# Storing a token's residual row with its mean and inverse deviation, and normalising it after the gather

## The chip, the cores and the metric

The kernel runs on one core of a Trainium2 chip. The metric is the device time of one execution in microseconds (us); of several runs the median is given. The engines are named as in the profile: PE is TensorE's matmul (PEld its weight load), DVE is VectorE, ACT is ScalarE, POOL is GpSimd, SP is SyncE, which here only issues DMAs.

## The reference

One layer of a gated cross-attention block on 32 sequences of 128 tokens, 256 wide, in float32: attention, then a feed-forward part in which each token goes to one of 14 experts. What the change touches is the second normalisation.

```python
x = x + tanh(g_xattn[0]) * attention(layernorm(x), ctx)      # 16 heads, causal mask
h = layernorm(x)                                             # (x - mean) / sqrt(var + 1e-5)
logits = h @ router_w                                        # 14 experts
e = argmax(logits); weight = softmax(logits)[e]
x = x + tanh(g_ffn[0]) * weight * (gelu(h @ w1[e] + b1[e]) @ w2[e] + b2[e])
```

So the expert part needs two things of every token: its normalised row `h`, for the first matmul, and its residual row `x`, to which the result is added.

## The kernel before

**Two stages.** In the attention stage a batch is one sequence of 128 tokens. A software pipeline runs over 32 batches; each engine has its own program, `step(t)`, that works on several batches at different points (`t.back(3)` is the batch whose scores are made in this step, `t.back(5)` the one whose rows are normalised). In the expert stage tokens are grouped by expert into 45 tiles ("slots") of 128 tokens. A slot's tokens are gathered from a table in HBM, `token_rows`, and results are scattered to the output.

**The row table.** A row of `token_rows` has `ROW = 2 * D` = 512 floats: the normalised row in the first 256, the residual row in the last 256. For batch `h` DVE makes the residual row (`residual`, L1017), its statistics (`row_stats` L1101, `row_moments` L1107), POOL the inverse deviation (L503, L508), and DVE the normalised row (`normed_rows`, L995 called from L1111). Only then does SP store the tile `rows` (256 KB) to the table: `store` at L389 waits for `h_ready`, which the normalisation signals. DVE's order in `step` is written by hand: `normed_rows` stands between the copy `transposed_probs(b, 1)` (L989) and the reciprocal of the softmax sums (L1038), which waits for ScalarE's last exponential.

**The expert stage.** Slot `s` uses ring place `r = s % 5`. POOL gathers 128 rows of 2 KB into `g_rows[:, r]` (`fetch`, L533; it may refill a place when `start_out` of the slot five earlier has read it, `base_ready`). PE transposes the normalised half (`up_in`, L1300) as soon as the gather has landed; DVE copies the result out of PSUM (`up`, L954); PE multiplies with `w1` (`up`, L1313, 16 matmuls); ACT applies gelu (L743); PE multiplies with `w2` (`down`, L1322, 8 matmuls). DVE's `start_out` copies the tokens' names and weights (L959) and forms the residual half plus the weighted bias (L963); its `result` adds the expert's output (L970); POOL scatters the sum to the output (`store`, L542). In the steady loop PE's order for slot `s` is the transposes of slot `s + 2`, the first matmul of slot `s + 1`, the second matmul of slot `s`; DVE's is `start_out(s)`, `up(s + 2)`, `result(s)`.

**Between the stages** (about 287 to 352 us of the span) an order written out by hand on every engine runs the first ten slots among the last batches. The first ten slots gather from batches 0 to 23 alone (`early_rows`). The names that a gather needs are loaded by SP (`load_names`), for slots 10 and up only after POOL has scattered the names of the last batch (L512). ACT issues the load of slot `s + 5`'s first weights (642 KB) after `base_ready` of slot `s` (`expert_in`, L747), and the gelu of slot `s + 1` stands behind that wait.

Of the kernel before, what the change touches and what calls it, by code (L numbers as in the profile page):

```python
# [30 lines left out]
ROW = 2 * D  # L31
# [93 lines left out]
def flamingo_kernel(nc, x, ctxt, gates, wq, wk, wv, wd, wd_turned, bqk, bv, bd, bd_column, rw, w1b, w2, consts, out):  # L125
# [5 lines left out]
    with ExitStack() as ctx:  # L131
# [51 lines left out]
        moments2 = sb("moments2", [P, 4, 2])  # L183
        rstd2 = sb("rstd2", [P, 4, 2])
# [43 lines left out]
        wd_turned_sb = g_rows[:, 3, :].rearrange("p (c n) -> p c n", c=DC)  # L228
        bd_spread = g_rows[:, 4, 0:D].rearrange("p (c n) -> p c n", c=DC)
        ones = g_rows[:, 4, D:D + P]  # L230
        g_xt = sb("g_xt", [P, 3, DC, P])
        hid_t = sb("hid_t", [P, 3, FC, P])
        g_out = sb("g_out", [P, R, D])
# [96 lines left out]
        h_ready = sem("h_ready")  # L330
# [21 lines left out]
        fetch_named = sem("fetch_named")  # L352
        gx_transposed = sem("gx_transposed")
# [14 lines left out]
        def _(sp):  # L368
# [103 lines left out]
        def _(pool):  # L472
# [5 lines left out]
            idle_row = g_out[:, 0:2, :].rearrange("p r d -> p (r d)")  # L478
# [22 lines left out]
            def guarded(b, var, rs, counter):  # L501

                pool.tensor_scalar(rs[:, b.slot, 0:1], var, EPS, None, ALU.add).then_inc(counter, 1)  # L503

            def inverse_std(b, rs, counter, done_):

                hold(counter, b.n + 1)
                pool.tensor_tensor(rs[:, b.slot, 1:2], rs[:, b.slot, 0:1], half[:, :], ALU.pow).then_inc(done_, 1)  # L508
# [56 lines left out]
            def row_scale(h):  # L565

                hold(moments2_ready, h.n + 1)
                guarded(h, moments2[:, h.slot, 1:2], rstd2, rstd2_step)
                inverse_std(h, rstd2, rstd2_step, rstd2_ready)
# [11 lines left out]
            def centre(h):  # L581

                pool.tensor_scalar(from_mean[:, 1, :], rw_sum[:, :], moments2[:, h.slot, 0:1], None,
                                   ALU.mult).then_inc(centre_ready, 1)

            def finish_logits(h):
# [8 lines left out]
                pool.tensor_scalar(logits[:, h.slot, :], centred[:, :], rstd2[:, h.slot, 1:2], None,  # L595
# [12 lines left out]
            def step(t):  # L608
# [8 lines left out]
                if h.ok():  # L617
                    hold(moments2_ready, h.n + 1)
                    guarded(h, moments2[:, h.slot, 1:2], rstd2, rstd2_step)
                if a1.ok():  # L620
                    hold(moments_ready, a1.n + 1)
                    guarded(a1, moments[:, a1.slot, 1:2], rstd, rstd_step)
                if h.ok():
                    centre(h)
                if a1.ok():
                    inverse_std(a1, rstd, rstd_step, rstd_ready)
# [1015 lines left out]
```

## Time and profile before

| | |
|---|---|
| median of 3 runs | 492.26 us (491.57 to 493.03) |
| the profiled execution | 491.36 us |
| its span, from the first to the last instruction | 489.5 us |
| mean granted TensorE clock | 0.995 |
| busy: PE, DVE, POOL, ACT | 465.3, 345.0, 317.0, 311.7 us |
| DMA traffic | 73.05 MB, mean 149 GB/s |
| DVE, normalising the rows of a batch (L995, `rows`) | 32 instructions, 402 ns each |
| SP, storing `rows` | 32 DMAs of 256 KB |
| POOL, gathering `g_rows` | 45 indirect DMAs |

The span is the time that the trace covers; 1.86 us of the profiled execution lie outside it. "Busy" sums the time in which an engine executed an instruction. A number in brackets at the end of a timeline row is the time that the engine had been idle before the instruction, and what ended the idle time.

### The profile page before, as it was taken

Reading aid. Unit: us, or ns where it says so; the run is one execution under the profiler, and the core shown is the slowest. Engines: PE = TensorE matmul, PEld = TensorE weight load, DVE = VectorE, ACT = ScalarE, POOL = GpSimd, SP = SyncE. Lnnn points to the kernel's source line nnn. Section 1 sums busy time; section 2 is a strip of 40 time slices with the busy share of each in tenths; the row PEclk is TensorE's granted clock in tenths of the full one; section 3 lists DMA queues with packets and bytes.
Section 4 is the critical chain, followed back from the end, with each engine's and each line's share of the span. In section 5 each row is a group of like instructions: output and inputs, shape, how many; then the busy total and the mean of one; then the engine's idle time right before and its main releaser. Section 6 shows DMA issues by size and latency. Waiting matters only on the chain.

```text
span 489.5 us, 17018 instructions
## 1 busy us (share of the span) xinstructions
PE 465.3 (95%) x4854; PEld 406.8 (83%) x4855; DVE 345.0 (70%) x1108; ACT 311.7 (64%) x1450; POOL 317.0 (65%) x686
## 2 busy tenths in 40 slices
PE   3999999999999999999999998989999999999991
PEld 3888888888888888888888887879899999999991
DVE  2778999999999999999999997654344334334431
ACT  1689899889898898898898897342222332233230
POOL 5385577786776777777777776685655555655621
PEclk9999999999999999999999999999999999999997
DMA  7274565312312212212211157598988888978810
GB/s 235 53 244 152 166 184 172 73 52 57 74 45 62 66 43 72 57 50 78 44 56 55 29 168 218 157 241 281 306 260 277 271 273 268 295 262 263 265 44 1
DMA packets 37904, 73.05 MB, mean 149 GB/s; under 512 B 12761, under 2 KB 21471, under 8 KB 37856
## 3 DMA queue, kind: packets, MB, share of 16 engines
q1 hardware_dynamic: 24752, 32.13, 23.2%
q10 hardware_dynamic: 6048, 23.54, 15.1%
q0 software_dynamic: 7056, 16.79, 11.2%
q8 instruction: 24, 0.39, 0.4%
q14 instruction: 24, 0.20, 0.2%
HBM read 59.06 MB, written 15.07 MB: 151 GB/s over the span
## 4 chain that ended last, share of the span: by engine, by line
PE 75%; ACT 7%; DVE 5%; DMA 4%; issue 3%; POOL 2%; ACTq 0%; POOLq 0%; DVEq 0%
PE bank L1322 14%; PE bank L1313 14%; PE bank L1422 10%; PE bank L1353 10%; ACT arena L759 7%; PE bank L1412 5%; PE bank L1489 5%; PE bank L1345 5%; PE bank L1361 4%; DMA g_rows<-token_rows,fetch_idx 3%; PE bank L1300 2%; PE bank L1408 2%; DVE negmax L981 2%; PE bank L1340 2%; PE bank L1402 1%
## 5 line engine op out<-in xcount | busy, mean ns | idle before, releaser
L759 ACT ACTIVATE arena<-bank,negmax 128x128 f32<-128x128 f32 x512 | 179.2, 400 | 13.5 <-DVE negmax L981 13.5
L743 ACT ACTIVATE hid_t<-bank,w_ring 128x128 f32<-128x128 f32 x180 | 51.2, 368 | 114.6 <-PE bank L1313 90.6
L759 ACT ACTIVATION_READ_ACCUMULATOR arena<-bank,negmax 128x1 f32 x512 | 123.4, 241 | 0.0
L981 DVE TENSOR_REDUCE negmax<-bank 128x4 f32<-128x512 f32 x128 | 84.6, 682 | 8.2 <-PE bank L1345 7.3
L1313 PE MATMUL bank<-g_xt,w_ring 128*128 128x128 f32 x720 | 87.9, 275 | 0.4 <-DVE g_xt L954 0.4
L1322 PE MATMUL bank<-W,hid_t 128*128 x360 | 85.5, 381 | 1.4 <-ACT hid_t L743 0.7
L1313 PEld LDWEIGHTS bank<-g_xt,w_ring 128*128 128x128 f32 x720 | 84.6, 192 | 1.4 <-issue 1.0
L970 DVE SCALAR_TENSOR_TENSOR g_out<-bank,g_name,g_out 128x256 f32<-128x256 f32 x45 | 21.8, 484 | 86.2 <-PE bank L1322 86.2
L1353 PE MATMUL bank<-C,arena 128*128 128x128 f32 x512 | 78.5, 276 | 2.4 <-ACT arena L759 1.8
L1422 PE MATMUL bank<-arena 128*128 128x128 f32 x512 | 72.8, 286 | 7.4 <-DMA arena<-wk 6.4
L1422 PEld LDWEIGHTS bank<-arena 128*128 128x128 f32 x512 | 63.8, 196 | 13.9 <-issue 7.7
L1322 PEld LDWEIGHTS bank<-W,hid_t 128*128 128x128 f32 x360 | 65.0, 190 | 9.4 <-issue 2.2
L1353 PEld LDWEIGHTS bank<-C,arena 128*128 128x128 f32 x512 | 60.1, 141 | 13.1 <-ACT arena L759 3.5
L542 POOL DMA_INDIRECT out<-g_out,g_name x45 | 44.8, 996 | 35.3 <-DVE g_out L963 16.0
L533 POOL DMA_INDIRECT g_rows<-token_rows,fetch_idx x45 | 45.5, 1012 | 31.2 <-POOL fetch_idx L531 28.2
L767 ACT ACTIVATE arena<-bank 128x512 f32<-128x512 f32 x64 | 40.8, 638 | 23.0 <-PE bank L1353 22.9
L512 POOL DMA_INDIRECT token_names<-name,pos x32 | 34.5, 1078 | 15.7 <-issue 13.0
L989 DVE COPY arena<-bank 128x512 f32<-128x512 f32 x64 | 43.7, 682 | 1.1 <-PE bank L1353 0.7
L559 POOL COPY arena<-rinv 128x128 f32<-128x128 f32 x64 | 17.1, 292 | 40.4 <-DVE rinv L1038 40.0
L521 POOL TENSOR_TENSOR arena<-arena,C 128x256 f32<-128x256 f32 x64 | 37.6, 605 | 1.9 <-ACT arena L785 1.9
L1412 PE MATMUL bank<-arena 128*128 128x270 f32 x128 | 37.1, 411 | 0.0
L508 POOL TENSOR_TENSOR rstd<-rstd,half 128x1 f32<-128x1 f32 x64 | 35.2, 558 | 0.6
(149 smaller groups left out, 765.9 us busy)
## 6 DMA issues: line engine op xcount, KB each, us to landing
w_ring<-w1b ACTq DMA_DIRECT2D x35, 642.0 KB, 5.0
token_rows<-rows SPq DMA_DIRECT2D x32, 256.0 KB, 3.7
W<-w SPq DMA_DIRECT2D x14, 512.0 KB, 5.6
w_ring<-w1b SPq DMA_DIRECT2D x10, 642.0 KB, 7.5
arena<-x SPq DMA_DIRECT2D x32, 128.0 KB, 2.0
arena<-ctxt SPq DMA_DIRECT2D x31, 128.0 KB, 3.1
slot_names<-token_names SPq DMA_DIRECT2D x45, 1.0 KB
g_rows<-token_rows,fetch_idx POOLq DMA_INDIRECT x45, 5.2
```

Source lines behind the costliest of these rows:

```text
L533: pool.indirect_dma_start(out=g_rows[:, r, :], out_offset=None, in_=source, in_offset=bass.IndirectOffsetOnAxis(ap=fetch_idx[:, r:r + 1], ...
L542: pool.indirect_dma_start(out=out_rows, out_offset=bass.IndirectOffsetOnAxis(ap=g_name[:, r, 0:1], axis=0), in_=g_out[:, r, :], in_offset= ...
L743: ins = act.activation(hid_t[:, RING[k], ch, :], hid_bank[k][:, ch * P:(ch + 1) * P], ACT.Gelu, bias=w_ring[:, k, B1_AT + ch:B1_AT + ch + 1])
L759: ins = act.activation(probs[:, q, v, :], bank[q][:, v * P:(v + 1) * P], ACT.Exp, bias=negmax[:, b.par, h:h + 1], accum_out=rsum[:, b.par, ...
L767: act.activation(probs_t[:, q, :, :].rearrange("p v s -> p (v s)"), bank[4 + q % 2][:, :], ACT.Copy).then_inc(probs_t_scalar, 1)
L981: dve.tensor_reduce(negmax[:, b.par, q * HQ:(q + 1) * HQ], bank[q][:, :].rearrange("p (v k) -> p v k", v=HQ), axis=AX_X, op=ALU.max, negat ...
L989: dve.tensor_copy(probs_t[:, q, :, :].rearrange("p v s -> p (v s)"), bank[4 + q % 2][:, :]).then_inc(probs_t_vector, 1)
L1313: ins = pe.matmul(hid_bank[r][:, f * P:(f + 1) * P], w_ring[:, r, at:at + P], g_xt[:, RING[r], ch, :], start=(ch == 0), stop=(ch == DC - 1))
L1322: ins = pe.matmul(y_bank[r][:, 0:D], hid_t[:, RING[r], ch, :], W2[:, bass.ds(ex, 1), ch, :].rearrange("p e n -> p (e n)"), start=(ch == 0) ...
L1353: ins = pe.transpose(bank[4 + q % 2][:, v * P:(v + 1) * P], probs[:, q, v, :], ident)
L1412: ins = pe.matmul(at[:, 0:WIDE], attn_t[:, ch * P:(ch + 1) * P], wd_sb[:, ch, :], start=(ch == 0), stop=(ch == DC - 1))
L1422: ins = pe.matmul(bank[6][:, at + half_ * P:at + (half_ + 1) * P], w[:, ch, half_ * P:(half_ + 1) * P], src[:, ch, :], start=(ch == 0), st ...
```

## The change

A stored row becomes the residual row, its mean and its inverse deviation: 258 floats (1,032 bytes) instead of 512 (2,048 bytes). DVE's `bn_aggr` writes the mean and the variance straight behind the residual row, and POOL overwrites the variance by the inverse deviation. The normalisation of each batch (`normed_rows`, 32 instructions) goes, and SP's store waits for POOL's inverse deviation (`rstd2_ready`) instead of for DVE. In the expert stage DVE normalises each gathered tile into a new ring `g_xn` of three places (`norm`, 45 instructions), and PE's transposes wait for that (`gx_normed`) instead of for the gather. In the steady loop `norm(s + 3)` stands between `up(s + 2)` and `result(s)`; in the hand-written order each `norm` has a place of its own, and from slot 7 to slot 12 it stands just ahead of `result(s - 3)`. Three weight tiles of the start move from `g_rows` to `hid_t`, since `g_rows` is now too small for them.

```diff
-ROW = 2 * D
+ROW = D + 2
+MEAN = D
+RSTD = D + 1
...
-                hold(h_ready, b.n + 1)
+                hold(rstd2_ready, b.n + 1)
                 sp.dma_start(token_rows[bass.ds(b.n * P, P), :], rows[:, b.slot, :]).then_inc(row_stored[b.slot], 16)
...
+            def norm(r, s, rnd):
+
+                dve.wait_ge(rows_fetched[r], rnd * 16 + 16)
+                wait(dve, gx_transposed, s - 1)
+                dve.tensor_scalar(g_xn[:, RING[r], :], g_rows[:, r, 0:D], g_rows[:, r, MEAN:RSTD], g_rows[:, r, RSTD:ROW],
+                                  ALU.subtract, ALU.mult).then_inc(gx_normed, 1)
...
-            def slot(k, s, rnd, ahead=True):
+            def slot(k, s, rnd, left=R):
                 start_out(k, s, rnd)
-                if ahead:
+                if left > 2:
                     up((k + 2) % R, s + 2)
+                if left > 3:
+                    norm((k + 3) % R, s + 3, rnd + (k + 3) // R)
                 result(k, s)
...
-                if h.ok():
-                    normed_rows(h)
                 if b.ok():
                     reciprocal(b)
...
             maxima(last, 2)
+            norm(0, 0, 0)
             normalise(batch(30))
...
             transposed_probs(last, 0)
+            norm(1, 1, 0)
             residual(batch(30), bank[7])
...
             reciprocal(last)
-            normed_rows(batch(29))
             finish_logits(batch(29))
...
             row_moments(batch(30))
+            norm(2, 2, 0)
             up(2, 2)
...
             normalise(last)
-            normed_rows(batch(30))
             finish_logits(batch(30))
...
             result(0, 0)
+            norm(3, 3, 0)
             close_route(batch(29), 32)
             finish_logits(last)
             up(3, 3)
             start_out(1, 1, 0)
             choose(last)
+            norm(4, 4, 0)
             result(1, 1)
-            normed_rows(last)
             up(4, 4)
...
             remaining_tiles()
+            norm(0, 5, 1)
             result(2, 2)
...
             result(3, 3)
+            norm(1, 6, 1)
             start_out(4, 4, 0)
             up(1, 6)
             for s in range(4, EARLY):
+                norm((s + 3) % R, s + 3, (s + 3) // R)
                 result(s % R, s)
...
             def up_in(r, s, rnd, at=bank[3]):
 
-                pe.wait_ge(rows_fetched[r], rnd * 16 + 16)
+                pe.wait_ge(gx_normed, s + 1)
...
-                    ins = pe.transpose(at[:, ch * P:(ch + 1) * P], g_rows[:, r, ch * P:(ch + 1) * P], ident)
+                    ins = pe.transpose(at[:, ch * P:(ch + 1) * P], g_xn[:, RING[r], ch * P:(ch + 1) * P], ident)
```

## Rows read from the trace of the kernel before

**Rows 1.** Busy time by stretch (us, instructions), then granted clock, DMA share, GB/s

```profile
core 0: us, PE busy (x) PEld busy (x) DVE busy (x) ACT busy (x) POOL busy (x), PEclk, DMA share, GB/s
60.00:150.00 90.00, 89.75 (x1142) 76.26 (x1141) 84.78 (x277) 79.51 (x395) 67.00 (x171) 1.00 0.37 95
240.00:287.00 47.00, 46.55 (x604) 39.34 (x605) 44.28 (x153) 40.35 (x199) 34.42 (x91) 1.00 0.20 63
287.00:352.00 65.00, 59.47 (x522) 51.94 (x519) 40.13 (x150) 32.00 (x126) 44.51 (x77) 1.00 0.80 232
352.00:478.00 126.00, 126.00 (x876) 117.39 (x876) 47.60 (x132) 38.78 (x136) 69.10 (x93) 1.00 0.78 247
```

**Rows 2.** Instructions grouped by line and shape: busy us, mean ns | idle before

```profile
L995 DVE TENSOR_SCALAR arena<-arena,moments,rstd 128x256 f32<-128x256 f32 x32 | 21.4, 670 | 2.0 <-POOL rstd L508 2.0
...
L995 DVE TENSOR_SCALAR rows<-rows,moments,rstd 128x256 f32<-128x256 f32 x32 | 12.9, 402 | 0.0
...
L1038 DVE RECIPROCAL rinv<-rsum 128x16 f32<-128x16 f32 x32 | 8.1, 252 | 5.0 <-ACT arena L759 4.7
```

**Rows 3.** DVE's timeline in an ordinary batch (start, duration, instruction, idle before)

```profile
185.40 0.25 DVE L1038 RECIPROCAL rinv<-rsum 128x16 f32<-128x16 f32 x1 [0.19 <-ACT arena L759]
```

**Rows 4.** DVE and PE timeline around the step that also makes the first table

```profile
267.11 0.40 DVE L995 TENSOR_SCALAR rows<-rows,moments,rstd 128x256 f32<-128x256 f32 x1
267.43 0.24 DVE L1038 RECIPROCAL rinv<-rsum 128x16 f32<-128x16 f32 x1
...
268.07 1.08 PE L1345 MATMUL bank<-arena 32*128 32x256 f32 x16
269.92 0.66 DVE L981 TENSOR_REDUCE negmax<-bank 128x4 f32<-128x512 f32 x1
```

**Rows 5.** SP's waits for DVE's normalised rows: us in total, times, longest

```profile
SPq L392 <- DVE rows L995: 35.6, 16, 10.0
```

**Rows 6.** PE's timeline between the stages: transposes of slots 2, 3, 5, 6

```profile
306.82 0.44 PE L1300 MATMUL bank<-C,g_rows 128*128 128x128 f32 x2 [0.77 <-DMA g_rows<-token_rows,fetch_idx]
...
313.74 0.38 PE L1300 MATMUL bank<-C,g_rows 128*128 128x128 f32 x2
...
321.92 0.38 PE L1300 MATMUL bank<-C,g_rows 128*128 128x128 f32 x2
...
327.84 0.44 PE L1300 MATMUL bank<-C,g_rows 128*128 128x128 f32 x2 [1.37 <-DMA g_rows<-token_rows,fetch_idx]
328.69 1.56 PE L1322 MATMUL bank<-W,hid_t 128*128 x6 [0.41 <-issue]
...
346.48 1.99 PE L1322 MATMUL bank<-W,hid_t 128*128 x8 [0.70 <-ACT hid_t L743]
```

**Rows 7.** DVE's timeline between the stages, at the places of the new instructions

```profile
306.18 0.18 DVE L1107 BATCH_NORM_AGGREGATE moments<-stats 128x2 f32<-128x6 f32 x1
...
313.44 0.48 DVE L970 SCALAR_TENSOR_TENSOR g_out<-bank,g_name,g_out 128x256 f32<-128x256 f32 x1
...
317.64 0.40 DVE L995 TENSOR_SCALAR rows<-rows,moments,rstd 128x256 f32<-128x256 f32 x1
...
323.40 0.15 DVE L897 TENSOR_SCALAR t_e<-t_e 128x1 f32<-128x1 f32 x1
...
342.16 0.48 DVE L970 SCALAR_TENSOR_TENSOR g_out<-bank,g_name,g_out 128x256 f32<-128x256 f32 x1 [1.37 <-PE bank L1322]
```

**Rows 8.** POOL's timeline between the stages: a name scatter, and slot 10's gather

```profile
316.73 1.03 POOL L512 DMA_INDIRECT token_names<-name,pos  x1 [0.28 <-POOL name L602]
...
337.55 1.00 POOL L533 DMA_INDIRECT g_rows<-token_rows,fetch_idx  x1 [0.55 <-POOL fetch_idx L531]
```

**Rows 9.** Chain of waits: slot 2's gather (start, us)

```profile
301.25 5.52 DMA g_rows<-token_rows,fetch_idx
```

**Rows 10.** Gathers (L533), issue to landing, in 330 to 352 us

```profile
DMA to landing us min/median/max: 5.8/5.8/5.8
```

**Rows 11.** Gathers (L533), issue to landing, in 352 to 478 us

```profile
DMA to landing us min/median/max: 3.6/4.5/6.0
```

**Rows 12.** DVE's timeline in a slot of the steady expert loop

```profile
407.33 0.48 DVE L970 SCALAR_TENSOR_TENSOR g_out<-bank,g_name,g_out 128x256 f32<-128x256 f32 x1 [2.15 <-PE bank L1322]
```

More of the change, by code:

```diff
@@ L565, in row_scale @@
             def row_scale(h):
[L567 to L569 removed]
+                guarded_rows(h)
+                inverse_rows(h)
             def given_logits(c):
@@ L581, in centre @@
             def centre(h):
-                pool.tensor_scalar(from_mean[:, 1, :], rw_sum[:, :], moments2[:, h.slot, 0:1], None,
+                pool.tensor_scalar(from_mean[:, 1, :], rw_sum[:, :], rows[:, h.slot, MEAN:RSTD], None,
                                    ALU.mult).then_inc(centre_ready, 1)
@@ L594, in finish_logits @@
                 hold(logits_centred, h.n + 1)
-                pool.tensor_scalar(logits[:, h.slot, :], centred[:, :], rstd2[:, h.slot, 1:2], None,
+                pool.tensor_scalar(logits[:, h.slot, :], centred[:, :], rows[:, h.slot, RSTD:ROW], None,
                                    ALU.mult).then_inc(logits_ready, 1)
@@ L1016, in residual @@
                 wait(dve, row_stored[c.slot], c.round * 16)
-                dve.tensor_tensor(rows[:, c.slot, D:2 * D], at[:, 0:D], x_biased[:, c.slot, :],
+                dve.tensor_tensor(rows[:, c.slot, 0:D], at[:, 0:D], x_biased[:, c.slot, :],
                                   ALU.add).then_inc(x2_ready, 1)
@@ L1026, in finish_logits @@
                 dve.wait_ge(logits_summed, h.n + 1)
-                dve.scalar_tensor_tensor(centred[:, :], rw_sum[:, :], moments2[:, h.slot, 0:1],
+                dve.scalar_tensor_tensor(centred[:, :], rw_sum[:, :], rows[:, h.slot, MEAN:RSTD],
                                          summed[:, h.slot, :], ALU.mult, ALU.subtract).then_inc(logits_centred, 1)
@@ L1030, in finish_logits @@
                 dve.wait_ge(logits_centred, h.n + 1)
-                dve.tensor_scalar(logits[:, h.slot, :], centred[:, :], rstd2[:, h.slot, 1:2], -1.0,
+                dve.tensor_scalar(logits[:, h.slot, :], centred[:, :], rows[:, h.slot, RSTD:ROW], -1.0,
                                   ALU.mult, ALU.mult).then_inc(logits_ready, 1)
@@ L1100, in row_stats @@
                 dve.wait_ge(x2_ready, c.n + 1)
-                dve.bn_stats(stats2[:, c.slot, :], rows[:, c.slot, D:2 * D]).then_inc(stats2_done, 1)
+                dve.bn_stats(stats2[:, c.slot, :], rows[:, c.slot, 0:D]).then_inc(stats2_done, 1)
             def row_moments(c):
@@ L1106, in row_moments @@
                 dve.sem_inc(vector_waits, 1)
-                dve.bn_aggr(moments2[:, c.slot, :], stats2[:, c.slot, :]).then_inc(moments2_ready, 1)
-            def normed_rows(h):
-                normed(h, rows[:, h.slot, 0:D], rows[:, h.slot, D:2 * D], moments2, rstd2, rstd2_ready, h_ready)
+                dve.bn_aggr(rows[:, c.slot, MEAN:ROW], stats2[:, c.slot, :]).then_inc(moments2_ready, 1)
             def step(t):
@@ L1129, in step @@
                     wait(dve, xh_transposed, a1.n - 1)
-                    normed(a1, xn[:, a1.par, :], x_in[:, a1.slot, :], moments, rstd, rstd_ready, xn_ready)
+                    normed(a1)
                 if b.static and b.n == 0:
@@ L1273, in _ @@
             for k in range(R):
-                slot(k, SLOTS - R + k, SLOTS // R - 1, ahead=k + 2 < R)
+                slot(k, SLOTS - R + k, SLOTS // R - 1, left=R - k)
         @block.tensor
```

46 lines of the change are left out of this document (25 added, 21 removed).

## The prediction

> **What bounds the kernel now.** I read the busy time by stretch first. In the attention stage (60 to 150 us) PE is busy 89.75 of 90 us and in the expert stage (352 to 478 us) 126.00 of 126, both at full granted clock [rows 1]. Work that moves on another engine changes nothing there unless it makes PE wait, or ends a wait. PE's idle time lies in two places that the change touches: 0.45 us in 240 to 287 us, and 5.53 us in 287 to 352 us, between the stages [rows 1]. So I then read the timelines at those places, PE's for what it waits for and DVE's for where the new instructions go, and last the gathers' landing times. DVE is busy 84.78 of 90 us in the attention stage and 47.60 of 126 in the expert stage [rows 1]: the change takes from the fuller stage and gives to the emptier one.
>
> **Removed: 32 normalisations on DVE**, 402 ns each, 12.9 us of busy time [rows 2]. Almost none of it is on the path. In an ordinary batch the next DVE instruction is the reciprocal, and that still waits 0.19 us for ACT's last exponential after the normalisation [rows 3]; it waited 4.7 us for ACT in all [rows 2]. Without the normalisation DVE waits 0.5 us instead of 0.2, and the maximum of the next batch, which comes after the reciprocal, starts when it did. One step differs: the one that also makes the early table. There the reciprocal follows the normalisation at once, 0.32 us after its start, and the next batch's maximum starts at 269.92 us though its scores ended at 268.07 + 1.08 = 269.15 [rows 4]. DVE is the late one by 0.77 us, and PE then waits for the exponentials. Here the removal gives back its whole 0.32 us. Sum of the attention stage: **-0.32 us** (bounds -0.5 to 0).
>
> **Moved: the store of a batch's rows.** Its wait changes from DVE to POOL's inverse deviation, which exists before the old normalisation starts. SP waited for the normalised rows 16 times, 35.6 us in all [rows 5]; behind that wait on SP stand the next loads of inputs, and in the hand-written part loads of names and weights. They can only be issued earlier, and PE lacked none of them in 60 to 150 us, so I put this at nothing. The store itself falls from 256 to 129 KB.
>
> **Moved without cost:** `bn_aggr` and POOL's two instructions only write to other addresses, and the weight tiles of the start change their place.
>
> **Added: 45 normalisations on DVE.** The same instruction in the same shape took 402 ns on `rows` and 670 ns on `arena`, in another place of the same step [rows 2]; so 0.40 to 0.67 us, and I take 0.41, since the row at 317.64 us, between the stages and beside a DMA instruction of POOL's, has 0.40 [rows 7]. In the steady loop DVE waits 2.15 us for PE before every `result` [rows 12], and that is where `norm(s + 3)` goes: 2.15 - 0.41 = 1.74 us are left, and PE transposes that slot only after the same `down` for which `result` waits. So the loop, 126 us, costs **0** (bounds 0 to 0). The cover is gone if a gather lands so late that `norm` waits over 1.7 us; then `result`, `start_out`, and with it ACT's weight load and POOL's next gather, are behind it on DVE. Gathers there take 3.6 to 6.0 us, median 4.5 [rows 11], and are read two slots after their issue.
>
> Here the Trainium skill speaks against the change. The row first: the normalisation at 317.64 us began inside POOL's name scatter (316.73 to 317.76) and took 0.40 us, the same as elsewhere, and the scatter took 1.03 [rows 7, 8]. The page "SBUF — State Buffer", section "SBUF: two separate sides", says that a DVE instruction which uses both ports and a POOL instruction lock each other out for its whole length, and that DMA descriptors of POOL's are then held up. By it each `norm` could wait 1 us for a POOL DMA; by the row it waits for nothing. The sum goes by the row.
>
> **Between the stages** each wait of PE's is followed to what is late next. A `norm` delays the next DVE instruction by 0.32 us [rows 4] and PE's transposes by about 0.41 + 0.1 = 0.5 us.
>
> Slot 2: PE waits 0.77 us for the gather and starts at 306.82 [rows 6]. DVE is free at 306.36 [rows 7], so `norm` starts with the landing and PE starts 0.5 us after it. The gather, 5.52 us from its issue [rows 9], has half the bytes: between nothing and 0.4 us sooner (PE can't start before 306.36 + 0.5). Net +0.1 to +0.5, I take +0.35.
>
> Slot 3: PE transposes at 313.74, without a wait [rows 6]; now `norm` stands behind `result(0)`, which starts at 313.44 [rows 7]: 313.44 + 0.32 + 0.5 = 314.26, PE waits 0.5 us. DVE's routing work behind it is as late.
>
> Slot 5: PE transposed at 321.92 [rows 6], before DVE had finished the second table (last instruction at 323.40 [rows 7]). `norm` now stands behind that table. With the 0.35 and 0.5 us from above the table ends at about 324.4, `norm` at 324.8, and PE starts at 324.9: a new wait of some 2.2 us, the largest that the change makes. But the wait for slot 6's gather, 1.37 us, and the 0.41 us of PE's issue after it [rows 6] then go: PE has come late enough. From slot 5's transposes to the `down` that started at 328.69 PE's own work is 0.22 + 1.79 + 0.25 + 1.79 + 0.22 = 4.3 us (differences of starts in this stretch, 1.79 each for `down` and `up`). So it starts at 329.15: **+0.45 us** (bounds +0.1 to +1.0).
>
> Slot 10: `norm` stands ahead of `result(7)`, which started at 342.16 [rows 7]. From there a chain runs over `start_out(8)`, ACT's weight load and the gelu behind it to PE's wait of 0.70 us at 346.48 [rows 6]. Slot 10's gather was issued at 337.55 [rows 8], and the one gather of that stretch whose landing is told took 5.8 us [rows 10]. Lighter queues should bring it toward the 4.5 us of the later stage; I take 5.1, and 0.2 us of delay at the issue: 342.85, `result(7)` at 343.2. That is 1.05 us later than before, of which 0.45 is in the sum already: **+0.5 us** (bounds 0 at 4.5 us, +1.6 at 5.8). Slots 11 and 12 have 2 us more time.
>
> **Sum:** -0.32 + 0.45 + 0.5 = +0.6 us. The profiled execution (491.36 us, span 489.5) would take 492.0; it lay 0.9 us under the median of 492.26, and on the median's scale this gives **492.9 us**, own range 491.9 to 493.9.
>
> **Rivals.**
> Slower: the gathers land no earlier, that is, half the bytes do not shorten them (the change doesn't do what it says). It decides at slot 10. With 5.8 us it lands at 337.55 + 0.4 + 5.8 = 343.75, `result(7)` is at 344.1, 1.95 us later than before, and PE's second matmul of slot 9 with it. -0.32 + 1.95 gives +1.6: 493.9, and up to 494.5 if slot 11 is late too. For: DMA share 0.80 in that stretch [rows 1], so the latency is a queue's; against: this queue gets lighter by more than a tenth. It decides from a landing after 342.2 us. Chance 0.24.
> Slower: port lock. If `norm` had to wait for POOL's DMA instruction (1.03 us [rows 8]), the steady loop would still hide it (1.74 us are left), but slots 3 and 5 would pay 1 us each: 494.9. Against it stands the row at 317.64. Chance 0.06.
> Faster: DVE bounds the attention stage after all. DVE is idle 5.2 us in 90 [rows 1], and PE's batches there would close up. PE's whole idle time is 0.25 in those 90 us, so even with pauses of 0.1 us per batch hidden in its modelled ends this is at most 30 x 0.1 = 3 us: 492.9 - 3 = 489.9. Against it: the 0.19 us that the reciprocal waits for ACT [rows 3]. Chance 0.09.
>
> **How the numbers follow.** A measurement of this kernel can tell about 0.3%, 1.5 us, from no change. Forecast 0.61, gathers 0.24, port lock 0.06, attention 0.09. Faster by more than 0.3% is the attention case, 0.09; slower is the port lock and most of the gather case, 0.28 with the forecast's upper end; the rest, 0.63, is within 0.3%. The range takes the forecast's bounds and the gather case whole: 491.0 to 494.8.
>
> **What would show it.** In the changed trace: DVE's busy time in 60 to 150 us lower by about 4 us with PE's unchanged; the reciprocal's wait for ACT longer; the maximum at 269.92 earlier by 0.3 us; 45 normalisations of about 0.41 us; PE's transposes of slot 5 waiting some 2 us for DVE, those of slot 6 for nothing; `norm` of slot 10 waiting for its gather; PE without gaps from 352 us on. Wrong would be: normalisations over 0.6 us beside POOL's DMAs, waits of PE's in the steady loop, or a shorter period of the attention batches.

## The result, and the profile of the changed kernel

The changed kernel takes 495.38 us (median of 22 runs, 492.41 to 496.60), the kernel before 492.97 us in the runs beside it (22 runs, 490.88 to 496.83). The ratio is 1.0037, 95% interval 1.0022 to 1.0053: slower by some 1.8 us (the two medians lie 2.4 us apart, the two means 1.7; the ratio with its interval is the measure used here). The forecast was 492.9 us, 0.6 us over the kernel before, in a range of 491.0 to 494.8. It was built on a median of 492.26 us; on that scale the ratio gives 494.1 us, near the upper end of the range, while the median of 495.38 lies above it. A repetition gave 1.0038 (1.0017 to 1.0060).

The profiled execution (496.19 us) has a span of 494.1 us and a mean granted clock of 0.988. The lines of the kernel have shifted: the transposes of the gathered tile are L1317, `up` L1330, `down` L1339, `norm` L969, `result` L986, `start_out` L975 and L979, the gather L544, the scatter of results L553, the reciprocal L1056, the maximum L999. First the busy time by stretch, to be read against [rows 1]:

```profile
core 0: us, PE busy (x) PEld busy (x) DVE busy (x) ACT busy (x) POOL busy (x), PEclk, DMA share, GB/s
60.00:150.00 90.00, 89.77 (x1141) 76.27 (x1141) 81.97 (x267) 79.73 (x398) 66.47 (x170) 1.00 0.33 81
240.00:287.00 47.00, 46.73 (x587) 39.69 (x586) 42.80 (x148) 41.44 (x208) 34.04 (x87) 1.00 0.22 61
287.00:352.00 65.00, 58.79 (x523) 51.08 (x522) 42.96 (x161) 31.95 (x123) 43.39 (x79) 0.97 0.62 173
352.00:478.00 126.00, 125.48 (x878) 116.67 (x877) 59.48 (x166) 38.38 (x135) 71.09 (x96) 1.00 0.70 222
```

DVE lost work in the attention stage and PE kept its own; DVE gained 12 us in the expert stage, and PE is as full there (its idle 0.52 us lie at the entry of the loop; the kernel before has the same wait at 350.99 us, just ahead of the window). Between the stages PE is busy for less time, and the clock column has 0.97 where it had 1.00.

The new instruction and the reciprocal behind the removed one, grouped over the whole span (busy us, mean ns, idle before and what ended it), beside [rows 2]:

```profile
L969 DVE TENSOR_SCALAR g_xn<-g_rows 128x256 f32<-128x256 f32 x45 | 18.7, 415 | 2.7 <-DMA g_rows<-token_rows,fetch_idx 2.6
L1056 DVE RECIPROCAL rinv<-rsum 128x16 f32<-128x16 f32 x32 | 8.1, 252 | 13.5 <-ACT arena L768 13.4
```

DVE's timeline: the reciprocal in an ordinary batch [rows 3], and the maximum behind the early-table step [rows 4]:

```profile
187.42 0.25 DVE L1056 RECIPROCAL rinv<-rsum 128x16 f32<-128x16 f32 x1 [0.52 <-ACT arena L768]
...
271.67 0.66 DVE L999 TENSOR_REDUCE negmax<-bank 128x4 f32<-128x512 f32 x1
```

The scores that this maximum reads, on PE:

```profile
270.14 1.09 PE L1362 MATMUL bank<-arena 32*128 32x256 f32 x16
```

PE's timeline between the stages: the transposes of slots 0, 2, 3, 5, 6 and the matmuls around them, beside [rows 6]:

```profile
300.61 0.44 PE L1317 MATMUL bank<-C,g_xn 128*128 128x128 f32 x2 [1.14 <-DVE g_xn L969]
...
308.70 0.44 PE L1317 MATMUL bank<-C,g_xn 128*128 128x128 f32 x2 [0.35 <-DVE g_xn L969]
...
316.19 0.44 PE L1317 MATMUL bank<-C,g_xn 128*128 128x128 f32 x2 [0.40 <-DVE g_xn L969]
317.04 1.99 PE L1339 MATMUL bank<-W,hid_t 128*128 x8 [0.42 <-ACT hid_t L752]
...
326.96 0.44 PE L1317 MATMUL bank<-C,g_xn 128*128 128x128 f32 x2 [2.06 <-DVE g_xn L969]
327.83 3.02 PE L1339 MATMUL bank<-W,hid_t 128*128 x8 [0.43 <-ACT hid_t L752]
...
331.10 2.48 PE L1330 MATMUL bank<-g_xt,w_ring 128*128 128x128 f32 x16
333.42 0.38 PE L1317 MATMUL bank<-C,g_xn 128*128 128x128 f32 x2
333.64 1.89 PE L1339 MATMUL bank<-W,hid_t 128*128 x8
```

Three things are to be seen. PE waits for normalisations at slots 0, 2, 3 and 5, and no longer at slot 6. Behind the waits of slots 3 and 5 `down` starts 0.4 us late, as it did behind slot 6's in the kernel before. (The rows name a gelu as what ended this idle time, but it is that of the slot after: the gelu that the `down` at 327.83 needs had ended at 322.05 us.) And two matmul groups after slot 5's pause are long: 3.02 us for a `down` (1.99 at most elsewhere in this trace) and 2.48 for an `up` (2.02). There the records have the granted clock at 0.5, that is 1.2 instead of 2.4 GHz, from 328.6 to 332.0 us.

### The profile page after: what moved, and what is told of

It reads as the page before. It is cut to its first block, busy times and chain, and to the rows that moved or that the text cites. A ratio compares the mean times of both kernels' runs of the same rounds, so it can differ in the third digit from the quotient of the medians.

```text
span 494.1 us, 17110 instructions
## 1 busy us (share of the span) xinstructions
PE 468.8 (95%) x4854; PEld 409.9 (83%) x4855; DVE 350.5 (71%) x1121; ACT 312.6 (63%) x1450; POOL 317.5 (64%) x686
## 4 chain that ended last, share of the span: by engine, by line
PE 79%; ACT 9%; DVE 5%; issue 3%; DMA 1%; ACTq 0%; DVEq 0%; POOLq 0%; POOL 0%
PE bank L1330 16%; PE bank L1339 16%; PE bank L1439 10%; PE bank L1370 10%; ACT arena L768 7%; PE bank L1429 5%; PE bank L1362 5%; PE bank L1506 5%; PE bank L1378 5%; PE bank L1317 2%; PE bank L1425 2%; PE bank L1357 2%; DVE negmax L999 2%; PE bank L1419 2%; PE bank L1523 1%
## 5 line engine op out<-in xcount | busy, mean ns | idle before, releaser
L999 DVE TENSOR_REDUCE negmax<-bank 128x4 f32<-128x512 f32 x128 | 84.6, 682 | 9.5 <-PE bank L1362 8.5
L1330 PE MATMUL bank<-g_xt,w_ring 128*128 128x128 f32 x720 | 88.3, 276 | 0.2 <-DVE g_xt L963 0.2
L1339 PE MATMUL bank<-W,hid_t 128*128 x360 | 86.5, 384 | 1.4 <-ACT hid_t L752 1.3
L1330 PEld LDWEIGHTS bank<-g_xt,w_ring 128*128 128x128 f32 x720 | 85.1, 193 | 1.0 <-issue 0.4
L1339 PEld LDWEIGHTS bank<-W,hid_t 128*128 128x128 f32 x360 | 65.5, 192 | 9.6 <-issue 2.4
L986 DVE SCALAR_TENSOR_TENSOR g_out<-bank,g_name,g_out 128x256 f32<-128x256 f32 x45 | 21.7, 483 | 69.3 <-PE bank L1339 69.3
L553 POOL DMA_INDIRECT out<-g_out,g_name x45 | 44.8, 996 | 38.2 <-DVE g_out L979 14.6
L544 POOL DMA_INDIRECT g_rows<-token_rows,fetch_idx x45 | 45.5, 1011 | 31.3 <-POOL fetch_idx L542 28.3
L1362 PE MATMUL bank<-arena 32*128 32x256 f32 x512 | 34.8, 388 | 0.0
```

The costliest lines, as they stand in the source:

```text
L544: pool.indirect_dma_start(out=g_rows[:, r, :], out_offset=None, in_=source, in_offset=bass.IndirectOffsetOnAxis(ap=fetch_idx[:, r:r + 1], ...
L553: pool.indirect_dma_start(out=out_rows, out_offset=bass.IndirectOffsetOnAxis(ap=g_name[:, r, 0:1], axis=0), in_=g_out[:, r, :], in_offset= ...
L999: dve.tensor_reduce(negmax[:, b.par, q * HQ:(q + 1) * HQ], bank[q][:, :].rearrange("p (v k) -> p v k", v=HQ), axis=AX_X, op=ALU.max, negat ...
L1330: ins = pe.matmul(hid_bank[r][:, f * P:(f + 1) * P], w_ring[:, r, at:at + P], g_xt[:, RING[r], ch, :], start=(ch == 0), stop=(ch == DC - 1))
L1339: ins = pe.matmul(y_bank[r][:, 0:D], hid_t[:, RING[r], ch, :], W2[:, bass.ds(ex, 1), ch, :].rearrange("p e n -> p (e n)"), start=(ch == 0) ...
L1362: ins = pe.matmul(bank[q][:, ch * HT * P:(ch + 1) * HT * P], q_t[rt, b.par, ch, :], k_masked[rt, b.par, ch, :, :].rearrange("p v k -> p (v ...
```

## The experiments

Three lengths say where time goes, each a difference of starts in PE's timeline: the attention stage, from the scores of the third batch to those of the last; between the stages, from there to the `down` of slot 10 (the "tenth down" of the expectations); and the loop, from there to the last `down`. One trace each; "(half)" marks a stretch at half clock between the stages. The runs below the two kernels' first one have 12 executions each, wide_row and result_first 6.

| kernel | attention | between | loop | ratio to before (95%) |
|---|---|---|---|---|
| before | 261.24 | 57.98 | 123.00 | |
| before_again | 261.35 | 57.53 | 123.01 | 1.0005 (0.9983 to 1.0027) |
| pause | 261.28 | 57.31 | 123.01 | 0.9990 (0.9968 to 1.0011) |
| pause2 | 261.42 | 57.84 | 123.09 | 1.0008 (0.9989 to 1.0027) |
| changed | 261.04 | 60.63 (half) | 123.13 | 1.0037 (1.0022 to 1.0053) |
| after_again | 260.87 | 60.58 (half) | 123.00 | 1.0038 (1.0017 to 1.0060) |
| put_back | 261.50 | 60.74 (half) | 123.04 | 1.0048 (1.0022 to 1.0073) |
| wide_row | 260.82 | 60.91 | 123.13 | 1.0086 (1.0053 to 1.0119) |
| result_first | 260.88 | 61.40 | 123.14 | 1.0092 (1.0066 to 1.0119) |
| norm5_early | 260.93 | 59.37 | 123.20 | 1.0019 (1.0000 to 1.0037) |
| norm05_early | 260.88 | 58.55 | 123.14 | 1.0021 (1.0003 to 1.0039) |
| all_moved | 261.02 | 61.46 (half) | 123.01 | 1.0038 (1.0015 to 1.0062) |
| places | 261.05 | 59.06 | 123.00 | 1.0023 (0.9997 to 1.0049) |
| gather6 | 260.89 | 58.25 | 123.17 | 1.0013 (0.9994 to 1.0032) |

**The two kernels again.** Each was run once more, unchanged.

> The kernel before once more, beside itself, to see how its runs spread. The changed kernel's runs fall into two groups: 12 of 22 at 495.3 to 496.6 us with a mean granted clock of 0.988 to 0.990, 10 at 492.4 to 494.6 us with 0.992 to 0.994. Theory A (the new pause of PE at slot 5 brings the stretch at the half clock): the kernel before has no such pause, so its runs are nearly all at 0.993 and above and the ratio is 1.000 within 0.002. Theory B (half-clock stretches fall in any run, whatever the kernel): about half of its runs are at 0.988 to 0.990 too, some 2 us longer than the rest, and the difference of the medians is chance.

> The changed kernel once more, on the chip of the other kernels here and beside the kernel before. In the trace of the changed kernel and in those of the later runs the half-clock stretch near 22 us comes in both kernels; the one at 328.6 us was seen only in the changed kernel. Theory A (waits between the stages, and a half-clock stretch of 3.4 us after the pause at slot 5): 1.8 us over the kernel before, 1.0 us of it waits and the rest a half-clock stretch in about half of the runs, which shows as a group of runs at a mean clock of 0.988. Theory B (chance of the chip and the day): within 0.5 us of the kernel before, with the same groups of clocks.

The kernel before again has a half-clock stretch near 22 us, which its first trace had not, and the third batch's scores start at 36.58 us instead of 33.84. So the start of the span differs by 2.7 us between two executions of one kernel. That is part of the spread of the runs, it comes in both kernels, and the three lengths leave it out. Busy time and granted clock of the two kernels, first 20 to 28 us of the kernel before again, then 318 to 342 us of the changed kernel:

```profile
20.00:28.00 8.00, 7.48 (x65) 6.43 (x68) 4.26 (x13) 5.94 (x30) 3.40 (x10) 0.79 0.37 97
```

```profile
318.00:328.00 10.00, 7.51 (x57) 6.74 (x56) 8.06 (x42) 5.08 (x11) 7.37 (x13) 1.00 0.71 162
328.00:333.00 5.00, 5.00 (x25) 3.89 (x26) 1.98 (x6) 0.00 (x0) 4.06 (x5) 0.66 0.69 173
333.00:342.00 9.00, 9.00 (x65) 8.48 (x64) 4.40 (x12) 2.39 (x9) 5.58 (x9) 1.00 0.82 270
```

The stretch at 328 us is in both traces of the changed kernel and in none of the kernel before. A mean granted clock of 0.989 or less, as in those two traces, came in 9 of 22 and in 4 of 12 of its executions, and in 9 of 114 of the kernel before. The count is rough: with 0.990 it is 12 of 22, 7 of 12 and 14 of 114, and the trace of norm5_early below has a mean of 0.989 with the stretch near 22 us alone. What the stretch costs: from `down(3)` to the transposes of slot 6 the changed kernel took 333.42 - 327.83 = 5.59 us, and 4.02 in the run result_first, the same code at full clock: 1.57 us. Of the first expectation theory A held in kind, though only 2 of the 12 executions had 0.993 or more; B fell for this stretch and held for the one at the start. Of the second, theory A held: 1.0038.

**Slot 5's place.** One line is moved on DVE:

```diff
+            norm(0, 5, 1)
             take_early()
...
             remaining_tiles()
-            norm(0, 5, 1)
             result(2, 2)
```

> The changed kernel with slot 5's normalisation moved up on VectorE, from behind the second table to ahead of its first part (take_early); the gather of slot 5 had landed at 319.82 us, and VectorE comes there at 322.1 us. Theory A: PE's wait of 2.06 us at slot 5's transposes and the 0.43 us of issue behind it go, the wait for slot 6's gather comes back with about 1.4 us and 0.4 us of issue, as in the kernel before; net 0.5 to 1 us sooner, and the stretch at the half clock at 328.6 us goes with the long pause, another 1.7 us in the runs that had it: about 493.5 us, most runs at a clock of 0.992 and above. Theory B: waits alone, 494.6 to 495 us, and as many runs at 0.988 to 0.990 as before the move. A third: slot 6's gather is late enough that PE's pause only moves there with its whole length, and neither time nor clock changes: 495.4 us.

Slot 5's pause went, and in the trace the half clock with it (1 of 12 executions at 0.989 or less). Half of the loss went: 1.0019. But slot 6's wait did not come back; the next one stands at slot 8, and one more at the `down` of slot 9. PE's and DVE's timelines in this run:

```profile
337.65 0.41 DVE L969 TENSOR_SCALAR g_xn<-g_rows 128x256 f32<-128x256 f32 x1 [2.65 <-DMA g_rows<-token_rows,fetch_idx]
337.97 0.48 DVE L986 SCALAR_TENSOR_TENSOR g_out<-bank,g_name,g_out 128x256 f32<-128x256 f32 x1
```

```profile
338.11 0.44 PE L1317 MATMUL bank<-C,g_xn 128*128 128x128 f32 x2 [0.79 <-DVE g_xn L969]
339.01 1.99 PE L1339 MATMUL bank<-W,hid_t 128*128 x8 [0.46 <-issue]
...
349.80 1.99 PE L1339 MATMUL bank<-W,hid_t 128*128 x8 [1.34 <-ACT hid_t L752]
```

`norm(8)` waits 2.65 us for its gather with `result(5)` behind it. This is the mechanism that the prediction placed at slot 10.

**A pause of PE's at slot 5 alone.** The kernel before, with one wait more ahead of slot 5's transposes: for the second table (pause), or for `result(2)` behind it (pause2).

```diff
             up(4, 4, 0)
+            pe.wait_ge(out_ready, 3)
             up_in(0, 5, 1)
```

> The kernel before with one wait more: PE's transposes of slot 5 wait until VectorE has finished the second table (323.40 us), without any normalisation there. PE started them at 321.92 us. Theory A: PE pauses there for about 1.5 us instead of at slot 6's gather (1.37 us and 0.41 us of issue), so by the waits alone the time changes by 0 to +0.5 us; if a pause at this place brings a half-clock stretch, about half of the runs are 1.7 us longer: 493.0 to 495 us. Theory B: 493.0 to 493.5 us, clock of the runs as in the kernel before. Should the time come out at 493.0 with an unchanged clock, the slot 5 pause as such is not what costs.

> The kernel before with PE's transposes of slot 5 made to wait for VectorE's result(2), which stands behind the second table: a pause of about 2.0 us and 0.4 us of issue, as long as the changed kernel's at slot 5, with nothing else of the change. The shorter pause (1.48 us) brought no half-clock stretch and no time. Theory A (the half-clock stretch follows a pause of that length): a half-clock stretch at 326 to 333 us in some of the runs, a group of runs at a mean clock of 0.988, and 0.5 to 1.5 us more than the kernel before in the median. Theory B (the stretch needs the sum of the pauses of slots 2, 3 and 5 in the changed kernel, or comes from elsewhere): clock groups as in the kernel before, and 0 to 0.5 us more.

PE's timeline in pause2:

```profile
327.10 0.44 PE L1300 MATMUL bank<-C,g_rows 128*128 128x128 f32 x2 [1.91 <-DVE g_out L970]
327.97 1.99 PE L1322 MATMUL bank<-W,hid_t 128*128 x8 [0.43 <-ACT hid_t L743]
```

The pause is nearly as long as the changed kernel's (1.91 and 0.43 us against 2.06 and 0.43), and it costs nothing: 57.84 us between the stages, since PE then finds slot 6's gather landed and does not wait for it. Between the stages the clock stayed whole in both traces, and 1 of 24 executions had 0.989 or less. So a pause of that length at that place does not bring the half clock by itself. The pauses at slots 0 and 3 beside it do not always bring it either: the traces of result_first and wide_row, below, have all three (1.14, 0.40 and 2.00 us) and no such stretch. What decides between one execution and the next stays open.

**Slot 0 too, and four places at once.** norm05_early moves slot 0's normalisation as well; all_moved also slot 3's, and puts each `result` and the next `start_out` ahead of `norm` in the loop of slots 4 to 9; result_first does only that last edit.

```diff
             reciprocals()
+            norm(0, 0, 0)
             maxima(last, 1)
             maxima(last, 2)
-            norm(0, 0, 0)
```

```diff
             for s in range(4, EARLY):
-                norm((s + 3) % R, s + 3, (s + 3) // R)
                 result(s % R, s)
                 if s + 1 < EARLY:
                     start_out((s + 1) % R, s + 1, (s + 1) // R)
...
+                norm((s + 3) % R, s + 3, (s + 3) // R)
```

> The changed kernel with two normalisations moved up on VectorE: slot 5's as in the run with that move alone, and slot 0's from behind the third maximum of the last batch to ahead of its second (its gather had landed at 297.0 us, VectorE comes there at 298.95 us, PE asks at 299.4 us). Theory A: PE's wait of 1.14 us at slot 0's transposes goes as well; ScalarE's next exponential needs the second maximum at 300.12 us and gets it at about 299.9, so nothing comes in its place: 0.5 to 1.1 us less than with slot 5's move alone, about 492.6 us, level with the kernel before (492.97) or a little under it by the 0.3 us of the attention stage. Rival: slot 0's wait was given back later anyway, because slot 2's and slot 6's gathers end the next waits; then the time is that of slot 5's move alone.

> The changed kernel with one edit: in the hand-written loop of slots 4 to 9 each result and the next start_out stand ahead of the normalisation of slot s + 3, not behind it. In the run with slot 5's move VectorE's normalisation of slot 8 waited 3.30 us for its gather, with result(5) and start_out(6) behind it. Theory A (a normalisation that waits for its gather holds up results, and over start_out the next loads and gathers, as forecast for slot 10): 0.5 to 1 us less than the changed kernel in runs without the half-clock stretch, and no wait of VectorE for a gather in front of a result. Theory B: in the changed kernel slot 5's pause makes PE late enough that the gathers of slots 8 to 12 have landed; the edit changes nothing, within 0.3 us.

> The changed kernel with all four moves on VectorE: slot 0's normalisation ahead of the second maximum of the last batch, slot 3's ahead of the last residual, slot 5's ahead of take_early, and in the loop of slots 4 to 9 the results ahead of the normalisations. Theory A (each new wait of PE is a matter of the place of one normalisation): PE's waits for normalisations of slots 0, 3 and 5 are gone (1.14 + 0.82 + 2.49 us in the changed kernel), the gathers of slots 8 to 12 take the place of the latest; between the stages no longer than in the kernel before, and the attention stage 0.3 us shorter: 492.2 to 492.6 us where the kernel before has 492.5. Rival: PE is held by the gathers of slots 6 and 8, whose issue on POOL hangs on start_out and on the names, not on the place of a normalisation; then it is 493.5 us as with two moves.

In norm05_early slot 0's wait of 1.14 us goes, and the ratio does not move (1.0021): the rival held. At the `down` of slot 4 the two traces are level again, 32.81 us after the last scores in norm5_early and 32.75 here. PE is held at slots 3, 8 and 9 as there; the 0.8 us by which the stretch is shorter in this trace come at the `down` of slot 9, which waits 0.54 us for the gelu instead of 1.34. result_first is a plain miss, 1.0092 where 0 or a gain was expected. DVE and PE in it:

```profile
336.62 0.41 DVE L969 TENSOR_SCALAR g_xn<-g_rows 128x256 f32<-128x256 f32 x1
```

```profile
337.08 0.44 PE L1317 MATMUL bank<-C,g_xn 128*128 128x128 f32 x2
337.93 1.99 PE L1339 MATMUL bank<-W,hid_t 128*128 x8 [0.41 <-issue]
...
341.56 0.44 PE L1317 MATMUL bank<-C,g_xn 128*128 128x128 f32 x2
342.45 1.99 PE L1339 MATMUL bank<-W,hid_t 128*128 x8 [0.45 <-issue]
```

In result_first the normalisation ends at 337.03 and the transposes start at 337.08, too short a wait to be listed; yet `down` is 0.41 us late, and so in the next two slots (0.45, 0.43). From transposes to transposes such a slot takes 4.5 us (341.56 - 337.08), in the changed kernel 3.73 (340.89 - 337.16). So a wait of next to nothing costs 0.75 us a slot here, some 2.2 us for three, and from the `down` of slot 4 to that of slot 9 result_first is 2.4 us longer than the changed kernel (19.67 against 17.27). What the wait uncovers is argued, not shown: `down` reads its expert's number into a register first, and while PE is fed without a wait that reading is ahead of time. The matmuls behind slot 2's transposes, which need no such number, follow without a gap (308.98 behind 308.70 in the changed kernel, after a wait of 0.35 us).

In all_moved (1.0038) the three other moves do what they were made for: the `down` of slot 4 starts 32.44 us after the last scores, against 33.61 and 32.87 in the two traces of the kernel before. The edit of the loop then spoils it: `norm(7)` stands behind `start_out(5)`, which waits 1.33 us until the scatter of slot 0's result is done, and PE waits 1.28 us for `norm(7)`:

```profile
333.85 0.17 DVE L975 COPY g_name<-slot_names 128x2 int32<-128x2 int32 x1 [1.33 <-DMA out<-g_out,g_name]
```

```profile
335.00 0.44 PE L1317 MATMUL bank<-C,g_xn 128*128 128x128 f32 x2 [1.28 <-DVE g_xn L969]
```

**The bytes.** The changed kernel with the stored row padded to 512 floats, so that the gathers, and the stores of the rows, have the size of before.

```diff
-ROW = D + 2
+ROW = 2 * D
```

> The changed kernel with its stored row padded to 512 floats, so that gathers and stores move as many bytes as in the kernel before; nothing else differs (the padding is zeroed once at the start). It makes the rival of the prediction true, that half the bytes land no sooner. Theory A (the fewer bytes matter little, since slot 5's pause makes PE later than the gathers): gathers take about 5.2 us instead of 3.7, slot 2's transposes wait some 0.5 us longer, the rest is hidden: 0 to 0.7 us over the changed kernel, 495.3 to 496.0 us. Rival (a normalisation that waits for a late gather holds result and start_out behind it on VectorE): 1.5 us or more over the changed kernel, with VectorE waiting for gathers of slots 8 to 12 by several us.

DVE, ACT and PE in it, from `norm(10)` to the `down` of slot 9:

```profile
347.14 0.41 DVE L969 TENSOR_SCALAR g_xn<-g_rows 128x256 f32<-128x256 f32 x1 [2.85 <-DMA g_rows<-token_rows,fetch_idx]
347.46 0.48 DVE L986 SCALAR_TENSOR_TENSOR g_out<-bank,g_name,g_out 128x256 f32<-128x256 f32 x1
348.12 0.48 DVE L979 SCALAR_TENSOR_TENSOR g_out<-w_ring,g_name,g_rows 128x256 f32<-128x256 f32 x1
```

```profile
349.77 0.35 ACTq L744 DMA_DIRECT2D w_ring<-w1b  x1
350.25 1.14 ACT L752 ACTIVATE hid_t<-bank,w_ring 128x128 f32<-128x128 f32 x4 [4.70 <-issue]
```

```profile
351.53 1.99 PE L1340 MATMUL bank<-W,hid_t 128*128 x8 [2.24 <-ACT hid_t L752]
```

The rival of the expectation held. Slot 10's normalisation waits for its gather, `result(7)` and `start_out(8)` stand behind it, then ACT's weight load, its gelu, and PE for 2.24 us. The ratio rises from 1.0038 to 1.0086, and between the stages the trace has 60.91 us at full clock, where the changed kernel less its half-clock stretch has 59.0. So the halved bytes are worth some 2 us to the changed kernel; gathers took 4.5 us in the median here and 3.7 there. (Five of the 6 executions had a mean clock of 0.989 or less; the traced one, without a half-clock stretch between the stages, took as long as they did.) The kernel before has rows of this size and no such chain: in its trace no instruction of DVE's waits for a gather.

**The removal.** The changed kernel with 29 of the 32 normalisations put back, on DVE alone, into a tile that nobody reads.

```diff
+                if h.ok():
+                    old_norm(h)
                 if b.ok():
                     reciprocal(b)
```

> The changed kernel with the normalisation of each batch put back at its old place in the attention loop, on VectorE alone (29 of the 32, into a tile that nobody reads). It undoes the removal and keeps all the rest. Theory A (the removal is worth only the early-table step, where VectorE is the late one): from the third batch's scores to the last batch's scores 261.3 us as in the kernel before instead of 260.95, so 0.3 us over the changed kernel, 495.6 us. Rival (VectorE bounds the attention stage): 1 us or more over it. A third: nothing at all, the 0.3 us being of another origin, such as the store of the rows that no longer waits for VectorE.

The attention stage takes 261.50 us, 0.5 more than in the changed kernel (261.04 and 260.87): theory A, a little larger. The ratio, 1.0048 (1.0022 to 1.0073), cannot be told from the changed kernel's; the length of the stage is what shows it.

**Places chosen by the traces.** places has slot 0's, 3's, 4's and 5's normalisations moved up, in the loop `result`, `norm`, `start_out`, and on POOL slot 8's gather ahead of a scatter; gather6 also puts slot 6's gather ahead of two name scatters.

```diff
             refetch(5)
-            names(batch(29))
             refetch(6)
+            names(batch(29))
             refetch(7)
...
             store(0, 0)
-            store(1, 1)
             refetch(8)
+            store(1, 1)
```

> The changed kernel with the places of its normalisations chosen by the traces so far. On VectorE: slot 0's ahead of the second maximum of the last batch, slot 3's ahead of the last residual, slot 4's ahead of choose(last), slot 5's ahead of take_early, and in the loop of slots 4 to 9 the result, then the normalisation of slot s + 3, then start_out (with the normalisation behind start_out too, PE's transposes came 0.05 us too early for it, and each time 0.4 us of issue were laid bare). On POOL: slot 8's gather ahead of the scatter of slot 1's result, since with slots 0 and 5 moved the normalisation of slot 8 waited 3.30 us for that gather. Theory A (the loss lies in the places): no wait of PE for a normalisation but slot 2's 0.35 us; from the last scores to the tenth down 57.0 to 57.8 us (58.9 in the changed kernel without its half-clock stretch, 57.5 to 58.0 in the kernel before), the attention stage 0.3 us shorter than before: 492.0 to 492.6 us where the kernel before has 492.6. Rival (the gathers of slots 6 to 12 hold PE whatever VectorE does, since a normalisation adds 0.5 us behind each landing): 493.5 us, as with two moves.

> The kernel with the chosen places and one more move on POOL: slot 6's gather ahead of the two name scatters of batches 28 and 29 that stood before it. In the run with the chosen places VectorE's normalisation of slot 6 waited 2.55 us for that gather (issued at 319.34 us, landed at 327.9) and PE 1.94 us for the normalisation; the other new waits were gone. Start_out of slot 1, which the gather must follow, ends near 316.6 us there, so it can be issued some 2.5 us sooner. Theory A (the rest of the loss between the stages is this one gather and the normalisation in series with it): PE's wait at slot 6 goes, from the last scores to the tenth down 57.0 to 57.8 us instead of 59.06, and 491.6 to 492.4 us where the kernel before has 492.5 to 493.0. Rival (the end of the stretch hangs on the names of the last batch, slot 10's gather and ScalarE's load behind start_out, which come when they come): the wait moves to the down of slot 9 and its gelu, 59 us, and the time stays at 493.1 us.

In places the waits at slots 0, 3, 5 and 8 are gone, and slot 6's has come: DVE waits 2.55 us for the gather, PE 1.94 us for the normalisation. In gather6 that is gone too. DVE, no longer held by that gather, comes to `start_out(5)` early and waits there for the scatter of slot 0's result, issued at 327.14 us, and PE waits for DVE's copy behind it:

```profile
334.43 0.17 DVE L975 COPY g_name<-slot_names 128x2 int32<-128x2 int32 x1 [3.10 <-DMA out<-g_out,g_name]
```

```profile
335.67 2.02 PE L1330 MATMUL bank<-g_xt,w_ring 128*128 128x128 f32 x16 [1.44 <-DVE g_xt L963]
```

The rival held in kind both times: a removed wait made room for the next. The scatter of slot 0's result had already held `start_out(5)` in norm5_early (1.50 us) and in all_moved. gather6 is level with the kernel before (1.0013, 0.9994 to 1.0032). No version tried was faster than the kernel before.

## Why the prediction came out as it did

**The attention stage: right.** -0.32 us was forecast; in the traces the stage is 0.2 to 0.5 us shorter. It comes from the named step: the maximum was 0.77 us behind its scores [rows 4] and is now 0.45 behind (271.67 - 270.14 - 1.08). In an ordinary batch the reciprocal waits 0.52 us for ACT instead of 0.19, as forecast, and put_back takes the gain away again. The rival that DVE bounds the whole stage, up to 3 us faster, did not come. DVE's busy time fell by 2.8 us in 60 to 150 us, not by 4: an instruction of 0.40 us starts the next one after 0.32 [rows 4], and busy time counts an overlap once.

**The new instruction and the steady loop: right.** 45 normalisations of 415 ns (0.41 forecast); DVE still waits 1.8 us for PE before a `result` (1.74 forecast); the loop is 0 to 0.2 us longer.

**The port lock: did not happen.** 41 of the 45 normalisations overlap a DMA instruction of POOL's in time; all 45 take 0.415 us in the mean, 0.59 at most. One pair, DVE and POOL:

```profile
405.79 0.41 DVE L969 TENSOR_SCALAR g_xn<-g_rows 128x256 f32<-128x256 f32 x1
```

```profile
405.66 1.00 POOL L553 DMA_INDIRECT out<-g_out,g_name  x1 [0.67 <-DVE g_out L979]
```

So the prediction was right to go by its row. The rival's time, 494.9 us, is near the measured one by chance; its mechanism is not there. The Trainium skill, page "SBUF — State Buffer", section "SBUF: two separate sides", has a DVE instruction in a 2-port mode and a POOL instruction lock each other out. This trace shows no such lock for this instruction beside POOL's indirect DMAs; whether the instruction uses both ports no run shows.

**Between the stages: the sum about right, by luck; its terms not.** Forecast +0.45 and +0.5, together +0.95 us. Measured: 60.6 less the 1.57 us of the half clock is 59.0, against 57.5 to 58.0: +1.0 to +1.5. But the terms lie elsewhere.
- Slot 0 was left out. The prediction followed slots 2, 3, 5, 6 and 10; `norm(0)` stands behind the third maximum of the last batch, and PE waited 1.14 us for it, though the gather had landed. It hardly counts: without that wait (norm05_early against norm5_early) slot 2's transposes come only 0.15 us sooner after the last scores, 11.72 against 11.87 us.
- Slots 3 and 5 waited as forecast: 0.40 (0.5 forecast) and 2.06 (2.2 forecast), and slot 6 for nothing. The step that failed is the 4.3 us of "PE's own work" from slot 5's transposes to the `down` behind slot 6's. It took 5.15 us at full clock (328.30 to 333.45 in result_first), and 5.11 in pause2. Its first term, 0.22 us from the transposes to `down`, is that of transposes that did not wait. Behind transposes that wait it is 0.87 us here, 0.85 at slot 3, and was 0.85 already at slot 6 of the kernel before (328.69 - 327.84, [rows 6]): the 0.41 us of issue that the prediction struck off there come back at slot 5. At that `down` the changed kernel, less its half-clock stretch, is 1.6 to 2.3 us late, not 0.45. PE's timeline in result_first:

```profile
328.30 0.44 PE L1317 MATMUL bank<-C,g_xn 128*128 128x128 f32 x2 [2.00 <-DVE g_xn L969]
329.17 1.99 PE L1339 MATMUL bank<-W,hid_t 128*128 x8 [0.43 <-ACT hid_t L752]
...
333.19 0.38 PE L1317 MATMUL bank<-C,g_xn 128*128 128x128 f32 x2
333.45 1.99 PE L1339 MATMUL bank<-W,hid_t 128*128 x8
```

- Slot 10's +0.5 (its own figures, 1.05 less 0.45, make 0.6) did not come: `norm(10)` started at 345.38 us without a wait for its gather, issued at 339.6, and `result(7)` behind it still waited 1.05 us for PE. PE, already late, waited less for the gelu too (0.45 us against 0.70). That is where 0.5 us and more were given back, and why the sum still fits: one term too small and one that did not come. With gathers of the old size the chain does come, in wide_row. DVE and PE in the changed kernel:

```profile
345.38 0.41 DVE L969 TENSOR_SCALAR g_xn<-g_rows 128x256 f32<-128x256 f32 x1
346.84 0.48 DVE L986 SCALAR_TENSOR_TENSOR g_out<-bank,g_name,g_out 128x256 f32<-128x256 f32 x1 [1.05 <-PE bank L1339]
```

```profile
350.91 1.99 PE L1339 MATMUL bank<-W,hid_t 128*128 x8 [0.45 <-ACT hid_t L752]
```

**The granted clock: missing.** The prediction took PE's clock as whole, as in the trace of before. The changed kernel loses 1.57 us to a half-clock stretch behind its pauses; by the mean clocks this came in some 13 of 34 executions, which would be 0.6 us in the mean (0.9 if the 19 at 0.990 or less all had it). With -0.3 for the attention stage, +1.0 to +1.5 between the stages and 0.1 for the loop that estimate makes 1.4 to 1.9 us, up to 2.2 with the larger count, and 1.8 were measured. Of the 2.5 us from 492.9 to 495.38, 1.2 are the cost above the forecast 0.6, another 0.7 that the kernel before came out at 492.97 in these runs and not at 492.26, and the rest is the median, which lies further off than the ratio.

## What to carry to other kernels

An instruction that waits for a DMA and is put on a busy engine brings its wait to all that is queued behind it; ask of every place not what the instruction costs but what stands behind it if the DMA is late. List all the places of a hand-written order, the first one too, and count what an engine must do again after a wait: here 0.4 us ahead of `down`, behind waits of 0.05 to 2.06 us alike. And where each removed wait is followed by another one of like size, as here in five versions, the stretch has several chains of like length, and moving one step will not shorten it.

## What the runs showed of the hardware

The granted clock fell to half (1.2 GHz) for 3.4 us in the middle of the kernel, at 328.6 us, when PE, after a pause of 2.06 us, its transposes and 0.43 us of issue, had been busy again for 0.8 us. In all_moved it fell at 336.3 us, 0.5 us after waits of 1.28 and 0.41 us. Pauses of 1.91 and 0.43 us at slot 5 in the kernel before were not followed by such a stretch in the trace. Nor were the pauses of 1.14, 0.40 and 2.00 us in the traces of result_first and wide_row. A stretch at half clock near 22 us came in all traces but two, whatever the kernel. In those two, eight matmuls of the start that began at 13.31 and 13.36 us took 1.05 us; in the others the same eight, begun at 13.3 us or later, took 1.4 to 1.9 us, though the column of the granted clock has 1.00 there.
